# Decoder layer on one core: attention scores made one batch earlier, and token ranks summed by TensorE during the mixer's last heads

### Which function is being tuned?

```python
# attention: unchosen keys and values are zero, so 96 scores of each softmax are 0
k = (x @ Wk + bk) * mask ; v = (x @ Wv + bv) * mask
attn = softmax(q @ k.T * scale) @ v @ Wo + bo
x = layernorm(x + attn)
# mixer, heads of 8 channels, ctx is both k and v
kv = einsum('bhil,bhjl->bijhl', ctx, ctx)
y = causal_conv(kv, ssm_kernel) + kv * D
x = layernorm(x + einsum('bijhl,bhil->bjhl', y, x))
# experts
scores = sigmoid(x @ gate_w.T)
topv, topi = top_k(scores, 2)
topv = topv / topv.sum(-1, keepdims=True)
y = mlp(x, sw1, sw2, sw3) + sum_e(mlp(x, w1[e], w2[e], w3[e]) * weight_e)
x = layernorm(x + y)
```

### Which lines change?

Attention: TensorE makes the scores of batch b+3 in step b, where it made those of b+2. The queries are read where they lie, so ScalarE's copy of them goes. The clamp of the maxima at zero is folded into the shift, and ScalarE's exponential works on the unclamped maxima, with log(96) added and clamped later. The normalised x1 is written by ScalarE, with a shift that GpSimd makes. Loops over batches are written out.

Mixer's end: one-hot rows are made in five sets as heads finish, and TensorE adds up ranks and counts in PSUM with matmuls by ones, in place of the scan on VectorE. The last heads' instructions are put in another order. Positions come in two halves. The weights of the two choices are made on GpSimd with power operations, and the loads of w2 are issued by SP. Only the core is shown:

```diff
...
                 load_parts(b, b)
-            steps(sp, lambda b, k: load_parts(b + RING, k), n=B - RING, first=4, last=4, ways=RING)
+            sp.wait_ge(prod_done, 2 * HEADS)
+            for b in range(RING, B):
+                load_parts(b, b % RING)
+                if b - RING < W2_PARTS:
+                    r = slice((b - RING) * E // W2_PARTS, (b - RING + 1) * E // W2_PARTS)
+                    sp.dma_start(w2s[:, r, :, :], w2[:, r, :, :]).then_inc(w2_in, 16)
...
@@ -642,24 +647,23 @@
             scores(1, 1)
             weigh(0, 0)
             turn_scores(1, 1)
+            scores(2, 0)
             turn_attn(0, 0)
             def step(b, j):
-
-                def has(d):
-                    return not known(b) or b + d < B
-                if has(2):
-                    scores(b + 2, j)
-                if has(1):
+                if b + 1 < B:
                     weigh(b + 1, 1 - j)
                 project(b, j)
-                if not (known(b) and b < 2):
+                if b >= 2:
                     turn_x1(b - 2, j)
-                if has(2):
+                if b + 2 < B:
                     turn_scores(b + 2, j)
-                if has(1):
+                if b + 3 < B:
+                    scores(b + 3, 1 - j)
+                if b + 1 < B:
                     turn_attn(b + 1, 1 - j)
-            steps(pe, step, first=3, last=3)
+            for b in range(B):
+                step(b, b % 2)
...
@@ -724,29 +731,59 @@
             pe.wait_ge(gate_in, 16)
+            def rank_of(g):
+
+                lo, hi = HOT_SETS[g]
+                pe.wait_ge(hot_ready, g + 1)
+                if g == 0:
+                    pe.wait_ge(prod_done, 2 * HEADS - 1)
+                    pe.matmul(p_rank[:, 0:1, :], cstb[:, B_STRI:B_STRI + P], hot[:, 0:1, :], start=True, stop=True)
+                for n in range(lo * TOP, min(hi * TOP, NB - 1)):
+                    pe.matmul(p_rank[:, n + 1:NB, :], cstb[:, B_ONES:B_ONES + P],
+                              hot[:, n:n + 1, :].to_broadcast([P, NB - 1 - n, E]), start=(n == 0), stop=False)
+                lo = max(lo * TOP, 1)
+                return pe.matmul(p_rank[:, lo:hi * TOP, :], cstb[:, B_STRI:B_STRI + P], hot[:, lo:hi * TOP, :],
+                                 start=False, stop=(hi == HEADS))
+
+            def count_of(lo, hi):
+
+                if lo == 0:
+                    pe.wait_ge(parts_ready, TAIL)
+                for n in range(lo * TOP, hi * TOP):
+                    last = pe.matmul(p_count, cstb[:, B_ONES:B_ONES + P], hot[:, n, :], start=(n == 0), stop=(n == NB - 1))
+                return last
+
             def second(h, j):
-                more = not (known(h) and h == HEADS - 1)
-                if not (known(h) and h < 3):
+                if h >= 3:
                     turn_x2(h - 3, 1 - j)
-                if not (known(h) and h < 4):
+                if h >= 4:
                     score(h - 4, j)
-                if more:
-                    convolve(h + 1, 0, 1 - j)
-                    convolve(h + 1, 1, 1 - j)
-                else:
-                    turn_x2(HEADS - 3, 1)
-                    score(HEADS - 4, 0)
+                convolve(h + 1, 0, 1 - j)
+                convolve(h + 1, 1, 1 - j)
                 turn_back(h, j)
-            for h in range(HEADS):
+            for h in range(HEADS - 1):
                 second(h, h % 2)
+            turn_x2(HEADS - 4, 0)
+            score(HEADS - 5, 1)
+            rank_of(0)
+            turn_back(HEADS - 1, 1)
+            turn_x2(HEADS - 3, 1)
+            score(HEADS - 4, 0)
+            pe.wait_ge(ffn_in, 16 * 2)
+            shared_up(0, 0, 0)
+            rank_of(1)
             turn_x2(HEADS - 2, 0)
             score(HEADS - 3, 1)
+            shared_up(0, 0, 1)
+            rank_of(2)
             score(HEADS - 2, 0)
-            pe.wait_ge(ffn_in, 16 * 2)
-            shared_up(0, 0, 0)
+            count_of(0, HOT_SETS[2][1])
             turn_x2(HEADS - 1, 1)
             score(HEADS - 1, 1)
-            shared_up(0, 0, 1)
+            rank_of(3)
+            count_of(*HOT_SETS[3])
+            rank_of(4)
+            count_of(*HOT_SETS[4]).then_inc(rank_done, 1)
...
-
-            def rank():
-
-                pe.wait_ge(hot_ready, 1)
-                pe.matmul(p_rank, cstb[:, B_STRI:B_STRI + P], hot[:, :, :], start=True, stop=True)
-                pe.matmul(p_sum, cstb[:, B_ONES:B_ONES + P], hot[:, :, :].rearrange("p n e -> p e n"), start=True, stop=True
-                          ).then_inc(rank_done, 1)
...
@@ -912,26 +943,24 @@
             def chase(b, j):
                 v.wait_ge(s_done, b + 1)
-                if not (known(b) and b < 1):
-                    v.wait_ge(negm_ready, b)
-                v.tensor_reduce(mx[:, :], p_s[:, :].rearrange("p (h k) -> p h k", k=KEEP), AX.X, ALU.max,
+                if b >= 2:
+                    v.wait_ge(z_ready, b - 1)
+                v.tensor_reduce(mx[j][:, :], p_s[:, :].rearrange("p (h k) -> p h k", k=KEEP), AX.X, ALU.max,
                                 negate=True).then_inc(mx_ready, 1)
                 v.wait_ge(mx_ready, b + 1)
-                v.tensor_scalar(negm[j][:, :], mx[:, :], 0.0, None, ALU.min).then_inc(negm_ready, 1)
-                v.wait_ge(negm_ready, b + 1)
-                if not (known(b) and b < 1):
+                if b >= 1:
                     v.wait_ge(t_done, b)
-                v.tensor_tensor(shifted[:, :].rearrange("p (h k) -> p h k", k=KEEP),
-                                p_s[:, :].rearrange("p (h k) -> p h k", k=KEEP),
-                                negm[j][:, :].rearrange("p (h o) -> p h o", o=1).to_broadcast([P, NH, KEEP]),
-                                ALU.add).then_inc(shifted_ready, 1)
+                v.scalar_tensor_tensor(out=shifted[:, :].rearrange("p (h k) -> p h k", k=KEEP),
+                                       in0=mx[j][:, :].rearrange("p (h o) -> p h o", o=1).to_broadcast([P, NH, KEEP]),
+                                       scalar=0.0, in1=p_s[:, :].rearrange("p (h k) -> p h k", k=KEEP),
+                                       op0=ALU.min, op1=ALU.add).then_inc(shifted_ready, 1)
             def normalise(b, j):
...
@@ -948,19 +977,9 @@
                 v.wait_ge(res_ready, b + 1)
                 v.bn_stats(stats[:, :], res[j][:, :]).then_inc(stats_ready, 1)
...
-                if not (known(b) and b == 0):
-                    x1_out(b - 1, 1 - j)
+                if b >= 2:
+                    v.wait_ge(shift1_ready, b - 1)
                 v.bn_aggr(mv[j][:, :], stats[:, :]).then_inc(mv_ready, 1)
-
-            def x1_out(b, j):
-                v.wait_ge(rstd_ready, b + 1)
-                if not (known(b) and b < 2):
-
-                    v.wait_ge(x1_stored[j], (b - j) * 8)
-                    v.wait_ge(x1T_done, b - 1)
-                v.tensor_scalar(x1r[j][:, :], res[j][:, :], mv[j][:, 0:1], rstd[j][:, 0:1], ALU.subtract,
-                                ALU.mult).then_inc(x1_ready, 1)
...
@@ -1067,27 +1101,34 @@
                     second(h - 1, 1 - j)
                 if h >= 2:
                     part_low(h - 2)
+                for g in range(2):
+                    if h - 4 == HOT_SETS[g][1]:
+                        hot_of(g)
...
             last = HEADS - 1
-            second(last, 1)
-            scores_in(last - 2)
-            scores_out(last - 2)
-            index_find(last - 2)
+            hot_of(2)
+            sum2(last, 1)
+            residual2(last, 1)
+            stats_of2(last, 1)
+            v.wait_ge(stats2, HEADS)
+            v.wait_ge(shift2_ready, last - 1)
+            spread2(last, 1)
+            scores_of(last - 3)
             part_rest(last - 1)
+            scores_of(last - 2)
             part_low(last - 1)
-            v.memset(upto[:, 0:1], 0.0).then_inc(upto_zero, 1)
-            scores_in(last - 1)
-            scores_out(last - 1)
-            index_find(last - 1)
+            scores_of(last - 1)
+            hot_of(3)
+            scores_of(last)
+            hot_of(4)
             part_rest(last)
-            part_low(last)
-            scores_in(last)
-            scores_out(last)
-            index_find(last)
-            v.wait_ge(logit_ready, HEADS)
-            v.tensor_copy(ixf[:, :].rearrange("p (b k) -> p b k", k=TOP), bestix8[:, :, 0:TOP]).then_inc(ix_out, 1)
...
-            v.wait_ge(ix_out, 1)
-            v.tensor_tensor(hot[:, :, :],
-                            cst[:, C_N:C_N + E].rearrange("p (o e) -> p o e", o=1).to_broadcast([P, NB, E]),
-                            ixf[:, :].rearrange("p (n o) -> p n o", o=1).to_broadcast([P, NB, E]),
-                            ALU.is_equal).then_inc(hot_ready, 1)
...
-            then(v.tensor_scalar(sg[:, :, :], sg[:, :, :], 1.0, None, ALU.add))
-            then(v.reciprocal(sg[:, :, :], sg[:, :, :]))
-            then(v.tensor_tensor(sgsum[:, :], sg[:, :, 0], sg[:, :, 1], ALU.add))
```

(203 more changed lines are left out.)

71 lines of the change are left out of this document (38 added, 33 removed).

### What did one profiled run look like?

How to read it: one execution, slowest core, us unless ns; L and a number is a source line. 1 busy time by engine, 2 the same in 40 slices (tenths; PEclk the granted TensorE clock), 3 DMA queues, 4 the chain that set the end, 5 groups by cost and what they waited for, 6 DMA issues and landing times.

```text
span 424.9 us, 7182 instructions
## 1 busy us (share of the span) xinstructions
PE 364.7 (86%) x2062; PEld 261.3 (62%) x2062; DVE 237.1 (56%) x656; ACT 173.7 (41%) x499; POOL 206.0 (48%) x323
## 2 busy tenths in 40 slices
PE   1889698889987999999977899996899999997690
PEld 0364387767765878887873677773567666664230
DVE  5820448888884877777755742221454555553170
ACT  0212424445452244444344222331576767675042
POOL 3201164554655866667712177771254545455182
PEclk9999959999998999999986999997999999998966
DMA  8940079800105433444350587745899999882782
GB/s 245 342 116 2 0 249 367 323 25 25 37 34 156 124 101 102 114 116 122 91 88 4 141 208 210 211 155 96 132 176 172 163 179 159 184 158 76 232 274 100
DMA packets 88480, 61.71 MB, mean 145 GB/s; under 512 B 60401, under 2 KB 82209, under 8 KB 88449
## 3 DMA queue, kind: packets, MB, share of 16 engines
q1 hardware_dynamic: 79536, 33.90, 37.7%
q0 software_dynamic: 7248, 24.28, 17.2%
q10 hardware_dynamic: 1664, 3.15, 2.1%
HBM read 22.48 MB, written 26.24 MB: 115 GB/s over the span
## 4 chain that ended last, share of the span: by engine, by line
PE 57%; DVE 11%; POOL 10%; issue 9%; DMA 7%; SPq 2%; ACT 2%; DVEq 0%; ACTq 0%; POOLq 0%
POOL xsd L1593 7%; PE p_t L810 7%; PE p_o L694 6%; PE p_k L788 6%; PE p_qs L788 6%; PE p_k L675 3%; PE p_qs L598 3%; PE p_k L676 3%; PE p_k L677 2%; DMA xall<-in_x_dram 2%; PE p_qs L798 2%; DVE mx L917 2%; DMA xp<-xsd 2%; PE p_k L559 2%; DVE negm L920 2%
## 5 line engine op out<-in xcount | busy, mean ns | idle before, releaser
L1600 POOL DMA_INDIRECT ypd<-room,idw x47 | 45.5, 969 | 59.3 <-ACT room L1402 58.0
L810 PE MATMUL p_t<-roomy 88*128 x282 | 38.6, 272 | 1.5 <-ACT room L1402 1.5
L1593 POOL DMA_INDIRECT xsd<-w13room,pos x32 | 31.2, 974 | 9.7 <-issue 8.5
L1449 POOL TENSOR_TENSOR kbd<-shared_room,cst 128x512 f32<-128x512 f32 x16 | 16.7, 1047 | 30.3 <-ACT shared_room L1259 20.4
L788 PE MATMUL p_k<-w13room,xp 128*128 x144 | 27.1, 326 | 4.6 <-DMA xp<-xsd 4.0
L810 PEld LDWEIGHTS p_t<-roomy 88*128 88x128 bf16 x282 | 26.6, 97 | 5.5 <-issue 2.1
L720 PE MATMUL p_qs<-sw13s,xp 128*128 128x352 bf16 x96 | 29.9, 323 | 0.0
L1500 POOL TENSOR_TENSOR room<-ctxr 128x768 f32<-128x768 f32 x16 | 27.3, 1706 | 5.2 <-PE p_k L677 5.0
L720 PE MATMUL p_k<-sw13s,xp 128*128 128x352 bf16 x96 | 29.8, 322 | 0.0
L788 PE MATMUL p_qs<-w13room,xp 128*128 x138 | 25.5, 322 | 1.5 <-DMA xp<-xsd 0.8
L1334 ACT COPY x2T<-p_x 128x256 f32<-128x256 f32 x16 | 6.0, 372 | 45.0 <-PE p_x L703 45.0
(11 more groups left out here) (236 smaller groups left out, 908.3 us busy)
## 6 DMA issues: line engine op xcount, KB each, us to landing
xsd<-room POOLq DMA_DIRECT2D x3, 2352.0 KB, 15.2
w13room<-ypd SPq DMA_DIRECT2D x16, 256.0 KB, 6.2
ctxr<-in_ctx_dram SPq DMA_DIRECT2D x16, 192.0 KB, 3.1
w13room<-in_w_dram SPq DMA_DIRECT2D x16, 176.0 KB, 3.2
xsd<-room POOLq DMA_DIRECT2D x1, 2156.0 KB, 27.0
w13room<-in_xT_dram ACTq DMA_DIRECT2D x4, 512.0 KB, 4.9
xall<-in_x_dram SPq DMA_DIRECT2D x4, 512.0 KB, 9.3
toe<-kerd SPq DMA_DIRECT2D x16, 128.0 KB, 3.4
```

The costliest lines, as they stand in the source:

```text
L810: last = pe.matmul(p_ye, hp[j][:, q, k, :], w2s[:, bass.ds(e, 1), k, :].rearrange("p o n -> p (o n)"), start=(q == 0 and k == 0), stop=(q ...
L1593: g.indirect_dma_start(xsd, bass.IndirectOffsetOnAxis(pos[:, n:n + 1], 0), parts32[:, b, :], None).then_inc(scattered[k], 16)
L1600: g.indirect_dma_start(ypd, bass.IndirectOffsetOnAxis(idw[:, t, 0:1].bitcast(U32), 0), ys[k][:, :], None).then_inc(ys_stored[k], 16)
```

### How long did it take before?

| what | value |
|---|---|
| median of 3 runs | 423.34 us (422.72 to 427.63) |
| profiled execution, its own time | 426.76 us |
| its span in the trace | 424.9 us |
| mean granted TensorE clock | 0.944 |
| 64 to 110 us (attention), busy | TensorE 40.89, VectorE 39.70, ScalarE 22.05, GpSimd 24.49 of 46.00 us |
| 219 to 247 us (mixer's end, routing), busy | TensorE 23.39 of 28.00 us, granted clock 0.82 |
| 247 to 290 us (scatter and shared FFN), busy | TensorE 42.38, GpSimd 31.84 of 43.00 us |
| 290 to 392 us (experts), busy | TensorE 93.78 of 102.00 us |

### What was predicted before the run?

The prediction took VectorE's work and waits to bound attention batches, and GpSimd's weights, with the shared FFN as cap, to bound the mixer's end: 423.3 - 7 - 9 gives 407 us, range 399 to 415.

### Faster or slower?

The edit saved 3.3% of the run time.

The changed kernel takes 410.41 us (median of 4 runs, 408.47 to 413.61) against 424.14 us for the kernel before (422.72 to 427.63): ratio 0.967, 95% interval 0.958 to 0.977. The profiled execution took 408.59 us, with a span of 406.8 us and a mean granted clock of 0.968 (0.944 before). The two profiled executions lie further apart than the medians: their spans differ by 18.1 us, of which 14.8 lie ahead of the first expert tile.

The account below looks back on a forecast made before the run.

Parts of the forecast that it names:

- 7 us from the attention: Attention's steady stretch: a batch falls from about 4.45 us to 3.8 to 4.0; 0.5 us over 15 batches gives 7 us.
- 9 us from the mixer's end: Mixer's end: earlier positions, then weights as the limit; expert work starts 7 to 12 us earlier, taken as 9.
- the written-out loops: Attention's batch loops: named only in the slower case, where the unrolled attention gains nothing; slower by over 2% had chance 0.02.
- both named causes: Attention: scores a step earlier take VectorE's latency off TensorE's path; clamp and x1 output leave VectorE, about 0.9 us per batch.
- the first half of the positions: Mixer's end: with loads and scan off GpSimd and the last heads reordered, positions come near 231 us instead of 241.47.
- The three power operations: GpSimd's weights over 32, 32 and 16 elements: about 14 us, ending near 239; by a flat cost 4 us.
- the slope from one to two elements: GpSimd's power operation: 551 ns for one element, 712 for two, extended to 32, 32 and 16 elements.
- the other bound: Shared FFN: starts about 7 us sooner, keeps TensorE full to about 290 us, capping what an early scatter gives.

Follow-up runs that it names:

- the mixer's end alone: Only the changes at the mixer's end (w2 loads, scan, slot arithmetic, head order) put on the kernel before, attention unchanged: 421.11 us, ratio 0.989.
- cheap weights: The changed kernel with GpSimd's three power operations made multiplications, so the weights are not computed properly: 402.88 us, ratio 0.947 to the kernel before.

### Why the prediction held, and which of its steps did not

The prediction was 407 us, in a range of 399 to 415, by 7 us from the attention and 9 us from the mixer's end. The measured time is 410.41 us. The sum of the two terms was nearly right (16 us forecast, 14.8 us at the first expert tile in the profiles, 13.7 us by the medians of the whole time), but both terms were off, in opposite directions. That they made up for each other is luck.

**The main cause of the gain in the trace is the attention, and within it the loops that were written out.** The attention's stretch, from its first scores to the mixer's first convolution, fell from 78.2 to 67.2 us. The kernel before with nothing changed but the hardware loops of its attention written out has it at 72.3 us: 5.9 of the 11.0 us. The changed kernel with the scores back in their old place and VectorE's clamp and x1 output back too has it at 71.8 us, so those two, which the prediction built on, are worth 4.6 us. With GpSimd's old order put back as well it is 71.9 us, so that order is worth nothing. In whole time the loops alone gave 0.9% (0.5 to 1.3).

**The attention's term was mis-sized: 7 us forecast, 11.0 measured.** The prediction said that a batch took 4.45 us because scores were made in the step that shifts them and VectorE had too much to do, and would fall to 3.8 to 4.0 us. It fell to 3.49 us in the steady stretch. But with both named causes put back a batch still takes only 3.85 us. The prediction named the written-out loops once, as something that might bring nothing; the profile before had the signs that they cost something: 0.2 to 0.3 us of "issue" on TensorE before the scores of some batches, and pairs of batches in which one clamp took 0.17 us and the next 0.6 to 1.0 us next to a GpSimd multiplication. With the loops gone, TensorE's gap and most of these meetings were gone.

**The two named causes are worth more together.** These are the scores made a step earlier, and the clamp and the x1 output taken from VectorE. Undone singly, the earlier scores cost 4.0 us of the stretch and VectorE's lighter load 2.4, together 4.6 and not 6.4. Added singly to the kernel with neither (71.8 us), the earlier scores give 2.2 us (69.6) and VectorE's lighter load 0.6 (71.2), together 4.6 and not 2.8. Where that comes from shows when the stretch is cut at TensorE's first and last output projection (the product with Wo), in us:

| kernel | first scores to first projection | to last projection | to first convolution |
|---|---|---|---|
| before | 12.6 | 61.9 | 3.6 |
| before, loops written out | 12.5 | 56.5 | 3.3 |
| changed, both named causes undone | 12.5 | 56.1 | 3.2 |
| changed, scores in their old place | 11.9 | 53.4 | 5.9 |
| changed, VectorE's work back | 12.3 | 54.0 | 3.3 |
| changed | 9.1 | 52.6 | 5.5 |

In the middle piece each of the two alone gives more than half of what both give. In the first piece nearly all of the 3.4 us comes only with both. There the granted clock differs. Windows of 52 to 64 us (us, then busy time of PE, PEld, DVE, ACT, POOL with instructions, granted clock, DMA share, GB/s), for the changed kernel and then for it with the scores in their old place, with VectorE's work back, and with both undone:
```profile
52.00:64.00 12.00, 11.04 (x64) 9.93 (x65) 8.18 (x21) 4.26 (x10) 10.29 (x15) 0.86 0.66 234
```
```profile
52.00:64.00 12.00, 10.43 (x40) 8.72 (x40) 5.04 (x10) 2.49 (x6) 8.88 (x9) 0.57 0.53 189
```
```profile
52.00:64.00 12.00, 10.21 (x43) 9.02 (x44) 6.68 (x15) 2.42 (x7) 8.23 (x9) 0.58 0.67 239
```
```profile
52.00:64.00 12.00, 9.45 (x36) 7.97 (x36) 5.28 (x10) 2.07 (x5) 8.54 (x9) 0.58 0.52 185
```
A mean of 0.86 is some 3.4 us at half clock, one of 0.57 some 10. The difference of nearly 7 us at half speed can cost up to 3.4 us of TensorE's work (an estimate from these rows), as much as the first piece lost. The kernel before has 0.57 there, and with the attention part alone put on it 0.86. So the half clock can carry most of what only the two together give. No run held the clock, and why it rises sooner with both is not shown.

**The x1 output on ScalarE gave and took.** From the last projection to the first convolution it takes 5.5 to 5.9 us where ScalarE writes x1 and 3.2 to 3.6 us where VectorE does: in the changed kernel the critical path goes there through GpSimd's power operations, its multiplications for the mixer and the new shift. ScalarE's x1 output also waits until the store of two batches earlier has landed. While the zeroing of the expert buffer fills the DMA queues (360 GB/s from 60 to 84 us), a store of x1 takes 5 to 6 us, and ScalarE's exponentials stand behind that wait. The critical path of the changed kernel, 60 to 84 us (start us, us, what):
```profile
67.00 5.90 DMA x1d<-x1r
...
75.33 5.22 DMA x1d<-x1r
80.56 0.49 ACT probs L1304
```
TensorE waited 1.5 us for these exponentials there. With the clamp and the x1 output back on VectorE the stretch is 2.4 us longer, but the kernel took 409.31 us, 0.963 of the time before, which is not slower than the changed kernel. That this part of the change shortens the whole is thus not shown. That a third and fourth x1 buffer would win the 1.5 us back was not tried.

**The mixer's end was mis-sized: 9 us forecast (7 at least), 3.8 measured.** The kind of limit was right: the w2 loads and the scan no longer hold the scatter, the weights do. Measured from the last convolution, the first half of the positions comes 9.7 us sooner (its last operation starts 19.9 us behind it instead of 29.6), as forecast. The three power operations cost 13.8 us against an estimate of 14, so the slope from one to two elements held up to 32. What was too small was the rest. The forecast had the weights start near 225 us and end near 239, so that the last best scores had to come some 6 us sooner; behind the last convolution they come only 3 us sooner, and the small operations between the powers add 1 us. The first scatter is thus only 3.5 us sooner by that measure, and the first expert tile follows it by 46.0 us (46.3 before). The shared FFN, the other bound, begins 6.4 us sooner by that measure (7 were forecast) but then takes 54.8 us to its last batch instead of 52.0, the granted clock being 0.63 in its first 8 us. That did not matter here: with the mixer's end alone changed, the shared FFN took 52.0 us and the stretch was 77.5 us all the same. The scatter was the bound.

**The weights on GpSimd cost some 5 to 7 us.** With its power operations made multiplications, the changed kernel takes 402.88 us, 7.5 us less (401.18 without the longest of the four executions, 9.2 less). TensorE then goes from the shared FFN to the experts with no wait for the scatter. With the powers it waits some 3 us there, and runs the next 5 us at a mean granted clock of 0.71 instead of 1.00. About 2.5 us of the difference is the half clock at the start of the shared FFN, ahead of which both kernels issue the same work on TensorE, so it can't be put down to the weights; 5 to 7 us are left.

**The whole is more than its parts, and the clock can carry the rest.** The attention part alone gives only 1.1% (0.4 to 1.7), the mixer's end alone 1.1% (0.8 to 1.4), the whole 3.3% (2.3 to 4.3): some 4.5, 4.8 and 13.7 us, though the stretches of the trace nearly add up. Clearer by the intervals: the written-out loops alone have a ratio of 0.991 and the mixer's end alone 0.989, together 0.980 if they simply multiplied, while the kernel that has both and reads the queries in place measured 0.970 (0.967 to 0.973). What differs is the clock. The mean granted clock, median of each kernel's executions, is 0.944 before (on the chip on which the parts ran), 0.937 with the attention part alone, 0.957 with the mixer's end alone and 0.96 with both. In time at half clock that is some 47, 53, 36 and 32 us (an estimate from clock and span): against the time before, 5 more, 11 less and 16 less. The whole has thus some 10 us less at half clock than its parts would give, worth up to 5 us, where 4.4 us were to be explained. That the clock is the cause remains an estimate; what in the order of work sets it stays open.

### What carries over to other kernels?

A hardware loop over a pipeline of several engines is not free: write it out first, by itself, and measure it, before crediting a reordering that comes in the same edit with the gain. Undo two suspected causes together as well as singly, since what each is worth can depend on the other (here 2.2 and 0.6 us alone, 4.6 together). Compare the granted clock of the same stretch in both kernels before putting a gain down to an engine's load. A stretch that is shorter in the trace is not yet time won: look at the whole time of the same run. When small operations move to an idle engine, price them at their own width (a power operation that takes 0.55 us on one element took 5.4 us on 32), and ask what that engine's queue will then stand behind.

### What did the runs show of the hardware?

- GpSimd's power operation over 128 partitions took 0.55, 0.71, 2.90 and 5.43 us for 1, 2, 16 and 32 elements each, about 0.16 us for every further element. An addition of 32 elements took 0.25 us.
- VectorE's clamp of 16 elements takes 0.17 us alone and up to 0.995 us while GpSimd multiplies. In the kernel before it ended at 102.96 us, 0.04 us behind the end of GpSimd's operation at 102.92. The Trainium skill, page "SBUF — State Buffer", section "SBUF: two separate sides", says that the two engines share a port pair under an exclusive lock held for a whole instruction, on VectorE's side for operations in a two-port mode or with two SBUF inputs. By that rule the clamp, which has one input, would be held up only in such a mode, which no run here shows; that it ends right behind GpSimd's operation agrees with a lock rather than with a shared rate.
- A loop's edge on TensorE showed as 0.2 to 0.3 us of idle time with no releaser (0.23 us at 100.33 us in the kernel before; none with the loops written out). The Trainium skill, page "Advanced Engine Details and Errata", section "Control Flow Timing", gives about 51 ns for a branch and 108 ns for a compare and branch; the gap here is larger than either, and no run here tells the branch from the register arithmetic of the waits behind it.
- The spell at half clock at the attention's start (52 to 64 us) came in two lengths: a mean granted clock of 0.86 in that window in the three kernels that have the whole attention part (one with cheap weights, one without the mixer's end), and of 0.57 to 0.60 in the seven that lack some of it. These are single profiled executions.
